# Loads of the first context and of x issued by ScalarE's queue in a decoder layer

**Profiler page.** One profiled execution on the slowest core, in us unless ns is written; L12 is line 12 of the kernel. 1 busy time (PEld: TensorE's weight loads), 2 busy tenths in 40 slices (PEclk: granted clock), 3 DMA queues, 4 the chain that ended last, 5 costly groups with the idle time before them and its releaser, 6 DMA issues.

```text
span 195.1 us, 3884 instructions; the slowest of 8 cores (193.3 to 195.1 us)
## 1 busy us (share of the span) xinstructions
PE 186.0 (95%) x1566; PEld 155.1 (80%) x1566; DVE 138.0 (71%) x259; ACT 97.7 (50%) x212; POOL 24.0 (12%) x42
## 2 busy tenths in 40 slices
PE   7699999999998999999999899999999999999992
PEld 7599879977776766777776598999999999886771
DVE  0276459149479789789989895999697569979301
ACT  2352573656977946397569141285355025913000
POOL 2001600001650640082001100200000000000000
PEclk9998889999999999999999998999999999999999
DMA  5999966989980050230500292601565330000101
GB/s 88 304 296 254 320 145 174 190 166 330 205 312 24 0 193 25 66 152 13 205 3 3 82 234 118 215 2 41 177 215 194 93 146 0 0 3 0 47 0 47
DMA packets 9692, 24.81 MB, mean 127 GB/s; under 512 B 1839, under 2 KB 3119, under 8 KB 9676
## 3 DMA queue, kind: packets, MB, share of 16 engines
q1 hardware_dynamic: 9676, 24.58, 43.6%
HBM read 24.11 MB, written 0.46 MB: 126 GB/s over the span
## 4 chain that ended last, share of the span: by engine, by line
PE 73%; DVE 17%; DMA 4%; ACT 2%; issue 2%; POOL 1%
PE bank L91 19%; PE bank L93 19%; PE bank L92 18%; DVE slot_lo L907 5%; DMA raw<-in_xk 4%; PE bank L494 2%; DVE fly L1070 2%; PE bank L467 2%; DVE fly L1069 2%; DVE work L965 2%; PE bank L569 2%; PE bank L565 2%; PE bank L505 1%; PE bank L511 1%; PE bank L475 1%
## 5 line engine op out<-in xcount | busy, mean ns | idle before, releaser
L907 DVE TENSOR_TENSOR slot_lo<-raw,slot_hi 128x1024 fp32r<-128x1024 f32 (+3 forms) x48 | 51.4, 1107 | 16.3 <-ACT slot_hi L723 16.1
L723 ACT ACTIVATE slot_hi<-raw 128x1024 fp32r<-128x1024 f32 (+3 forms) x48 | 44.2, 972 | 12.2 <-DMA raw<-in_xk 7.6
L91 PE MATMUL bank<-slot_hi,xt_hi 128*112 128x256 f32 (+1 forms) x96 | 33.2, 346 | 0.7 <-DVE xt_lo L954 0.7
L93 PE MATMUL bank<-slot_hi,xt_lo 128*112 128x256 f32 (+1 forms) x96 | 30.8, 321 | 0.0
L92 PE MATMUL bank<-slot_lo,xt_hi 128*112 128x256 f32 (+1 forms) x96 | 30.8, 321 | 0.0
L91 PE MATMUL bank<-xt_hi,slot_hi 128*128 128x224 f32 x96 | 27.6, 287 | 0.1
L93 PE MATMUL bank<-xt_hi,slot_lo 128*128 128x224 f32 x96 | 26.4, 275 | 0.0
L92 PE MATMUL bank<-xt_lo,slot_hi 128*128 128x224 f32 x96 | 26.2, 273 | 0.0
L91 PE MATMUL bank<-slot_hi 128*128 128x376 f32 (+1 forms) x56 | 22.4, 401 | 2.1 <-DVE slot_lo L907 2.1
L92 PE MATMUL bank<-slot_lo,slot_hi 128*128 128x376 f32 (+1 forms) x56 | 20.8, 371 | 0.0
L93 PE MATMUL bank<-slot_hi,slot_lo 128*128 128x376 f32 (+1 forms) x56 | 20.7, 370 | 0.0
(11 more groups left out here) (117 smaller groups left out, 308.7 us busy)
## 6 DMA issues: line engine op xcount, KB each, us to landing
raw<-in_f SPq DMA_DIRECT2D x16, 512.0 KB, 5.1
raw<-in_g SPq DMA_DIRECT2D x8, 512.0 KB, 4.8
raw<-in_xk SPq DMA_DIRECT2D x4, 256.0 KB, 7.8
raw<-in_xv SPq DMA_DIRECT2D x2, 512.0 KB, 11.0
raw<-in_wq SPq DMA_DIRECT2D x2, 512.0 KB, 13.2
raw<-in_wk SPq DMA_DIRECT2D x2, 512.0 KB, 13.5
raw<-in_wv SPq DMA_DIRECT2D x2, 512.0 KB, 16.1
raw<-in_wo SPq DMA_DIRECT2D x8, 128.0 KB, 5.7
```

The costliest lines, as they stand in the source:

```text
L91: pe.matmul(out, w[0], m[0], start=start, stop=False, skip_group_check=skip)
L93: return pe.matmul(out, w[1], m[0], start=False, stop=stop, skip_group_check=skip)
L723: act.activation(hi, raw, ACT.Copy).then_inc(slot_hi[SLOT[name]], 1)
L907: dve.tensor_tensor(lo, raw, f32(hi), ALU.subtract).then_inc(slot_lo[SLOT[name]], 1)
```

**Starting point.**

| | before |
|---|---|
| time, median of 3 runs (lowest to highest) | 197.33 us (196.99 to 197.72) |
| profiled execution, its own time | 197.21 us |
| its span on the slowest core (all cores) | 195.1 us (193.3 to 195.1) |
| TensorE (PE) busy | 186.0 us, 95% |
| VectorE (DVE) busy | 138.0 us, 71% |
| ScalarE (ACT) busy | 97.7 us, 50% |
| DMA | 24.81 MB, mean 127 GB/s |
| chain that ended last | PE 73%, DVE 17%, DMA 4%, ACT 2% |

**Reference program.**

```python
x = x + self_attention(layernorm(x))            # 16 heads of 32, Wq, Wk, Wv, Wo, Wdown, Wup
x = x + cross_attention(layernorm(x), ctx_2048, mask)
x = x + ffn(layernorm(x))                       # W2 @ hadamard(silu(W1 x) * (W3 x))

# cross attention, the part that the kernel starts with
k = at @ Wk.T + bk                              # at: the context, 16 x 375 x 512
v = at @ Wv.T + bv
```

**Modification.** The four quarters of `ctx0` and the two rows of x are issued by ScalarE, ahead of its first copy. SyncE issues the four quarters of `xk` one after the other and then all that was on its queue besides. The order in which the pieces are split, multiplied and waited for stays.

```diff
@@ block.sync @@
-            for part in range(4):
-                load("xk", (part,))
-                load("ctx0", (part,))
+            load("xk")
             load("xv", (0,))
             sp.dma_start(bk[:], dram["bk"]).then_inc(s["bk_in"], 16)
-            for j in range(NB):
-                sp.dma_start(x[:, j], dram["x"][:, j]).then_inc(x_in[j], 16)
             load("xv", (1,))
             sp.dma_start(ident[:], dram["ident"]).then_inc(s["ident_in"], 16)
             load("wq")
@@ block.scalar @@
+            for part in range(PARTS["ctx0"]):
+                raw = piece("ctx0", part)[0]
+                act.dma_start(raw, dram["ctx0"].rearrange("p (c s) -> p c s", c=KC)[:, part:part + 1]).then_inc(slot_in[SLOT["ctx0"], part], 16)
+            for j in range(NB):
+                act.dma_start(x[:, j], dram["x"][:, j]).then_inc(x_in[j], 16)
             for part in range(4):
                 split_hi("xk", part)
                 split_hi("ctx0", part)
```

**After the run.** The kernel now needs 0.9% more time.

| | before | changed |
|---|---|---|
| time, median (lowest to highest) | 197.22 us (196.99 to 197.72), 4 runs | 198.92 us (198.38 to 199.07), 4 runs |
| ratio to the kernel before | | 1.009, 95% interval 1.0049 to 1.0132 |
| profiled execution: spans of the cores | 193.3 to 195.1 us | 193.3 to 196.8 us |

The changed kernel is slower by 1.7 us. Timed again beside the kernel before, on two chips, it gave 1.009 (1.0069 to 1.0112) and 1.0078 (1.0048 to 1.0109). In some executions of any of these kernels the cores of one die run longer at a lower clock; the ratios leave these executions out, the medians do not.

A forecast was written before the change was run, and what follows sets the result against it. The prediction took TensorE, waiting for data until its first key product, to bound the kernel: 197.33 plus 0.6 us for the later start, about 197.9, less 0.1 for ScalarE issuing later, gives 197.8 us, range 196.1 to 199.2.

The forecast's parts named there:

- The start would be 0.6 us later: First key product: the first key quarter shares the engines with the first context quarter, landing by about 8.65 rather than 8.05.
- The discount of 0.1 us: At the start: 0.1 us off the sum, as ScalarE may issue a little after SyncE, leaving the key quarter ahead.
- The issues were said to take under half a microsecond each: DMA issues at the start: under half a microsecond each, and alone not what the start waited for.
- TensorE has no gap behind its start: After the first key product at 10.01, TensorE runs without visible gap, so the end moves by about as much.
- The first half of xv would come 1.4 us later: Value weights: sharing with x, the first half completes some 0.44 MB later, at 318 GB/s 1.4 us.
- The slack of 1.4 us: Before the first value product: low part done at 17.36, TensorE there at 18.75; with the 0.6 us later start, covers xv's delay.
- The way to the other side: Loads from 2 to 6 us: second queue brings 318 GB/s forward, first quarters 1.5 us earlier, 195.8 us; faster by over 0.5%: 0.26.

**Why the prediction missed the loss.**

The forecast was 197.8 us, most likely within 0.5%, and 198.92 was measured: inside the range, but 0.9% slower than before instead of 0.2%. The larger cause is that the first half of the value weights lands too late, because x goes ahead of it. With that order alone, on a single queue and with ScalarE issuing nothing, the kernel took 1.0050 and 1.0123 times the time before on two chips, and the whole change 1.0078 to 1.009. The smaller cause is the later start: with the context alone on ScalarE's queue the kernel took 1.0058 and 1.0029 times the time before. Only on the second of these chips do the intervals of the two parts lie apart (1.0077 to 1.0170 against 1.0004 to 1.0054). Each cause can set the kernel's time through TensorE's clock, which fell to half on single cores behind either wait.

- **The start would be 0.6 us later, since the engines serve both queues in turn.** Right in size: over the 8 cores the first key product moved from 8.56 to 9.28. With the context alone on ScalarE's queue it was at 8.95 and 9.27. One execution's mean is not sharp: it was 8.56, 8.55 and 7.86 in the three profiles with these loads on one queue in the old order (the kernel before, and twice the one with only x moved ahead of the values), and 9.28, 9.32 and 9.36 in the three of the changed kernel. The Trainium skill, "DMA: Bandwidth & Descriptors", section "Queues, rings and completion order", says that each DMA engine goes round the queues that have work, packet by packet; these delays agree with it. The discount of 0.1 us for ScalarE issuing later was wrong: both engines issued first at 0.73 to 0.74 us. The issues were said to take under half a microsecond each; of the eight on the core that was read the last took 0.78.
- **TensorE has no gap behind its start, so the end moves as much as the start.** This failed on some cores. Core 1 had its first key product at 10.01 before and at 10.18 in the changed kernel, 0.17 us later, but idled 2.53 us ahead of it, then ran from 12 to 14 us at a granted clock of 0.50 and reached self-attention 1.3 us later (30.39 against 29.07). It had not waited for the value weights, and its span of 196.8 us is the longest of the execution, together with that of core 3. Such a fall behind the start was seen in two of the three profiled executions of the changed kernel, in the first one with the context alone on the second queue, and in none of the three executions in which SyncE issued all loads.
- **The first half of xv would come 1.4 us later.** Right: ScalarE took it at 15.87 in the mean instead of 14.40, 1.47 us later.
- **The slack of 1.4 us, and the later start, would cover it.** This is the step that failed. The slack was read on core 1, the slowest core before. It had the latest start of the eight (10.01, the mean 8.56), so its values began late (18.75, the mean 17.57) and it had more slack ahead of them than most. Worked out in the same way for every core before (start of the first value product, less the time at which ScalarE took xv and 2.33 us for both splits), the slack on cores 0 to 7 was 0.92, 1.37, 0, 0.04, 1.41, 0.63, 1.27 and 1.00 us, 0.83 in the mean, and core 2 already waited:

```profile
15.12 1.06 ACT L723 ACTIVATE slot_hi<-raw 128x1024 fp32r<-128x1024 f32 x1 [2.27 <-DMA raw<-in_xv]
16.22 1.23 DVE L907 TENSOR_TENSOR slot_lo<-raw,slot_hi 128x1024 fp32r<-128x1024 f32 x1 [2.78 <-ACT slot_hi L723]
17.50 0.55 PE L91 MATMUL bank<-slot_hi 128*125 128x512 f32 x1 [0.77 <-DVE slot_lo L907]
```

  A delay of 1.47 us in the mean, spread over cores with so little, made five of eight wait, the slowest of them 1.81 us. The later start did hide part of it: on the third chip x ahead of the values alone made all eight wait, up to 3.17 us, and the whole change, with a first key product 1.5 us later, made four wait, up to 1.96 us.
- **The clock was left out.** On core 3, one of the two slowest, TensorE idled 1.81 us and then ran from 20 to 24 us at a granted clock of 0.56 and 0.53, near the lower level of 1.2 GHz, where before it had 0.81. A core that waited 1.34 us and started its values at nearly the same time kept 0.89 and 1.00, reached the next stage 2.2 us sooner and ended 2.3 us sooner. The kernel's time is that of its slowest core, so one such fall can set it. In each of the three profiled executions of the changed kernel the slowest core had fallen to about half the clock: once behind the wait for the value weights, once behind the start, and in the first execution two cores tied, one of each kind. Not every wait brings one: with x ahead of the values alone, of two cores that waited 3.17 and 2.60 us, the first fell to 0.50 and the second stayed at 1.00. What decides this stays open.
- **The way to the other side, a second queue that brings the fast stretch forward by 1.5 us.** It did not come: with the context alone on the second queue the kernel took 1.0058 and 1.0029 times the time before, and in the second of these profiles its cores moved 150 GB/s in the mean from 2 to 6 us, where those of the kernel before moved 144. The same page of the Trainium skill, section "Rules for kernel authors", says that spreading DMAs over the issuing engines saves only issue time; the runs agree in that no kernel with a second queue was faster.
- **Not foreseen: ScalarE's sequencer.** Its six issues take until 5.81 and the table load until 7.13 on core 3, and until 8.20 on core 1. "ScalarE: Activation LUTs" of the Trainium skill, section "What ACT_TABLE_LOAD costs", gives about 1283 ns for the load, and the trace has 1.28 us. With x issued by GpSimd, ScalarE was free at 5.03 on that kernel's slowest core, but the first key product was at 9.45 in the mean: it then waited for data. So no loss in the mean was shown to come from it. On cores 1, 3 and 5 of the changed kernel the first split started the moment the table was there, and core 1 is one of the two slowest; what an earlier table would have given there was not tested apart from x.

What stays open is the exact share of the context's queue. Alone it cost 0.58% and 0.29%, with the first projection 0.2 to 0.35 us later; x ahead of the values alone cost 0.50% and 1.23%, with the first projection 0.9 to 1.1 us later. By these stage times x carries about three quarters. The mean span over all cores and timed executions, which depends less on one core, grew by 0.5 to 0.6 us with the context alone and by 0.9 with x ahead of the values alone, on either chip: by that x carries about six tenths. The two do not simply add (the whole change added 0.9 us on one chip and 1.25 on another), and the kernel before was profiled only once.

**What to carry to other kernels.**

Moving a transfer to another queue is a change of order: ask what it now shares the engines with, and count the bytes that end up ahead of each later piece. Read slack on every core, at the stage in question; the core that ends last may have more of it there than most. Look at every slow core before naming one cause: two with the same span of 196.8 us had lost it at different places. And price a new wait of TensorE with the clock behind it: core 3 of the changed kernel, at 0.56 and 0.53 for four microseconds, took 2.0 us longer from its first value product to self-attention than core 5, which kept 0.89 and 1.00, more than the 1.81 us that it had waited.

**What the hardware showed.**

- The clock behind a wait differs from core to core of one execution: after waits of 3.17 and 2.60 us at the same place, 0.50 to 0.56 against 1.00 for the next six microseconds, a difference of 2.7 us in the span.
- A fall to half the clock does not need a long wait, nor does every long wait bring one. Falls came behind idle times of 1.81, 1.96, 1.99 and 2.12 us; none came behind 2.14 us on core 1 of the kernel before, nor behind 2.53 us on core 1 in the second profile of the changed kernel.
- A granted clock of 0.81, between the two levels, goes more by chip than by kernel. In the profile of the kernel before all 8 cores ran from 20 to 26 us at 0.81; with x ahead of the values, profiled on another chip, seven of eight had 1.00 there. But the kernel before, timed on the three chips of the experiments, had mean granted clocks over the whole execution of 0.984, 0.998 and 0.993, and x ahead of the values had 0.986 on the first and 0.994 on the last of them. So it is not shown that the waits gave clock back.
- A transfer issued late is not quick on a queue of its own. The rows of x, issued at 12.46 us on ScalarE's queue behind ScalarE's first splits, were first used at 25.70, 13 us later; issued at 3.83 us they took 12.5 to 13.0 us to land, and on SyncE's queue before 9.6 to 9.7.
